# Four stage seams without a semaphore clear, earlier attention prologues, and another order of work in the middle's second phase

### What is the reference?

```python
x = x + L0_xattn(layernorm(x), ctx, ...)      # 16 heads, biases, masked keys
x = x + L0_ffn(layernorm(x), ...)             # 8 dense experts, top-2 gates
x = x + L1_xattn(layernorm(x), ctx, ...)      # 16 heads, masked keys
x = x + L1_ffn(layernorm(x), rhs)             # int8 product, row and column scales
x = x + L2_xattn(layernorm(x), ctx, ...)      # one head of width 256, layer norm of the result
x = x + L2_ffn(layernorm(x), ...)             # 8 routed experts, top 2 of 2 groups, silu(gate) * up, down
x = x + L3_xattn(layernorm(x), ctx, ...)      # 16 query heads, 4 key heads, rotary, relative bias
x = x + L3_ffn(layernorm(x), ...)             # 8 experts of capacity 320, overflow expert

# L2_ffn: the gate and the experts of the middle's second phase
scores = sigmoid(xf @ gate_weight.T)
topk_idx, topk_weight = top_2(scores + bias)  # within the two best groups
for e in range(8):
    y = y + where(topk_idx == e, topk_weight, 0).sum(-1) * (silu(xf @ gate_proj[e].T) * (xf @ up_proj[e].T) @ down_proj[e].T)
```

### What does the change do?

- Seams: `run_stage` no longer clears semaphores or meets at a barrier. `free_semaphores` does so twice: after attention 1 and after attn_gqa. The wait for the stores of the masked bias moves from the end of `moe0` to SyncE's part of attention 1.
- Attention prologues: VectorE takes the reciprocal of the deviations ahead of the value copy, and TensorE does the first tile's transposition and queries ahead of the value blocks.
- Middle, second phase: the transposes of the second half use two banks in turn; the four expert means are done in the order 1, 2, 3, 0, one behind the first ranks, two behind the second logits, and one behind the second ranks; the keys `gKB` are written by ScalarE (4 instructions with the scale in a prepared column) instead of VectorE (16); VectorE computes the slots of the first half before the variance, and the gates after the loop over blocks instead of before it; the first register loads of SyncE and TensorE are done earlier.

```diff
-def run_stage(c, stage, last=False):
-
+def run_stage(c, stage):
 
     with ExitStack() as c.stage_ctx:
-        c.stage_sems = []
         stage()
-    if not last:
-        c.nc.clear_and_free_semaphores(c.stage_sems)
-        c.nc.all_engine_barrier()
+
+
+def free_semaphores(c):
+
+    c.nc.clear_and_free_semaphores(c.stage_sems)
+    c.stage_sems = []
+    c.nc.all_engine_barrier()
...
     with nc.Block() as block:
+        @block.sync
+        def _(sp):
+            if n == 1:
+                for b in range(2):
+                    sp.wait_ge(c.masked_out[b], 16 * (NT // 2))
+
...
             dve_variance(c, chain, ve_ok)
+            dve.wait_ge(std_ok, 1)
+            nv.reciprocal(c.rstd[:, :], c.std[:, :]).then_inc(rstd_ok, 1)
             dve.wait_ge(w_in, 16 * n_in)
...
-            dve.wait_ge(std_ok, 1)
-            nv.reciprocal(c.rstd[:, :], c.std[:, :]).then_inc(rstd_ok, 1)
...
-            value_blocks()
             lnT(0, 0)
             queries(0, 0)
+            value_blocks()
             lnT(1, 1)
...
-            for b in range(2):
-                sp.wait_ge(masked_out[b], 16 * (NT // 2))
...
+WM_ORDER = (1, 2, 3, 0)
...
+    hmask_scaled = sb(c, "m2_hmask_scaled", [P, 2])
...
-    bank_rT, bank_y8, bank_xT, bank_pT = c.ps[0], c.ps[1], c.ps[2], c.ps[5][0:SK, 0:2 * P]
+    bank_rT, bank_y8, bank_pT = c.ps[0], c.ps[1], c.ps[5][0:SK, 0:2 * P]
+    bank_xT = lambda n: c.ps[4] if n >= NP + HALF // 2 and n % 2 else c.ps[2]
...
             sp.wait_ge(s["table_ok"], 1)
+            early = [sp.value_load(row0[0:1, b:b + 1], min_val=0, max_val=XROWS - P) for b in range(4)]
             sp.wait_ge(s["scat"], 16 * 2 * NT)
...
-                r0 = sp.value_load(row0[0:1, b:b + 1], min_val=0, max_val=XROWS - P)
+                r0 = early[b] if b < len(early) else sp.value_load(row0[0:1, b:b + 1], min_val=0, max_val=XROWS - P)
...
+            nv.tensor_scalar(hmask_scaled[:, :], c.hmask2[:, :], DH ** -0.5, None, ALU.mult).then_inc(s["hm_ok"], 1)
...
             value_stats(7)
+            slots(0)
             varianceB(1)
-            slots(0)
             inverse("B", 1)
...
-                    cols = slice(k * 512, (k + 1) * 512)
-                    nv.scalar_tensor_tensor(out=WGU[:, o, cols], in0=c.ps[4 + k][:, :], scalar=-1.0 / D, in1=WGU[:, o, cols],
+                    cols = slice(WM_ORDER[k] * 512, (WM_ORDER[k] + 1) * 512)
+                    nv.scalar_tensor_tensor(out=WGU[:, o, cols], in0=c.ps[4 + WM_ORDER[k]][:, :], scalar=-1.0 / D, in1=WGU[:, o, cols],
...
-            for b in range(B):
-                dve.wait_ge(s["krT_ps"], b + 1)
-                for g in range(G):
-                    for o in range(2):
-                        nv.tensor_scalar(c.gKB[:, b, g, o, :], bank_kT[b][:, g * SK:(g + 1) * SK],
-                                         c.hmask2[:, o:o + 1], DH ** -0.5, ALU.mult, ALU.mult)
...
-            for u in range(2):
-                e8 = lambda t: t[:, eights(u)].rearrange("p (i g) -> p i g", g=8)
-                chain(nv.tensor_tensor(e8(c.gates), e8(c.gates), e8(c.lg), ALU.mult))
...
                 if t >= 2:
                     result(t - 2)
+            for u in range(2):
+                e8 = lambda t: t[:, eights(u)].rearrange("p (i g) -> p i g", g=8)
+                chain(nv.tensor_tensor(e8(c.gates), e8(c.gates), e8(c.lg), ALU.mult))
...
             pT_copy(7)
+            pv_copy(7)
             sqrt("B", 1)
             xT_copy(NP + 4)
-            pv_copy(7)
...
+            act.wait_ge(s["hm_ok"], 1)
+            for b in range(B):
+                act.wait_ge(s["krT_ps"], b + 1)
+                for o in range(2):
+                    na.activation(c.gKB[:, b, :, o, :], bank_kT[b][:, 0:G * SK].rearrange("p (g k) -> p g k", k=SK), ACT.Identity,
+                                  scale=hmask_scaled[:, o:o + 1])
...
-                wait(pe, s["xT_ok"], 2 * n)
+                wait(pe, s["xT_ok"], 2 * (n - 1) if n > NP + HALF // 2 else 2 * n)
...
+            def expert_means(n):
+
+                k = WM_ORDER[n]
+                if n == 0:
+                    pe.wait_ge(s["w_in"], 16 * 5)
+                for o in range(KC):
+                    last = nt.matmul(c.ps[4 + k][:, :], c.ones[:, :], WGU[:, o, k * 512:(k + 1) * 512],
+                                     start=(o == 0), stop=(o == KC - 1))
+                last.then_inc(s["wm_ps"], 1)
...
             ranks(0)
+            expert_means(0)
             x_transpose(NP + 4)
...
             logits_back(1)
+            pe.wait_ge(s["pv_ok"], NP)
+            pe.wait_ge(s["stY"], NT)
+            expert_means(1)
+            expert_means(2)
             ranks(1)
-
-            pe.wait_ge(s["w_in"], 16 * 5)
-            for k in range(4):
-                for o in range(KC):
-                    last = nt.matmul(c.ps[4 + k][:, :], c.ones[:, :], WGU[:, o, k * 512:(k + 1) * 512],
-                                     start=(o == 0), stop=(o == KC - 1))
-                last.then_inc(s["wm_ps"], 1)
+            expert_means(3)
...
+            load_col = lambda t: pe.value_load(wcol[0:1, t:t + 1], min_val=0, max_val=7 * D)
+            cols = {t: load_col(t) for t in range(2)}
             transpose(0)
             transpose(1)
-            cols = {}
...
         run_stage(c, lambda: attn16(c, 1, False, HD ** -0.5, N_ATTN0 + N_ATTN1))
+        free_semaphores(c)
...
             run_stage(c, lambda: attn_gqa(c, d))
-        run_stage(c, lambda: moe3(c, d), True)
+        free_semaphores(c)
+        run_stage(c, lambda: moe3(c, d))
```

More of the change, by code:

```diff
@@ L724, in moe0 @@
     rel_in = [sem(c, f"m0_rel_in{j}") for j in range(2)]
-    masked_out = [sem(c, f"m0_masked_out{j}") for j in range(2)]
+    masked_out = c.masked_out
     row_in, row_ok, masked_ok = sem(c, "m0_row_in"), sem(c, "m0_row_ok"), sem(c, "m0_masked_ok")
@@ L985, in middle @@
              "hid_ok", "hT_ps", "hT_ok", "y_ps", "y_ok", "ne_ok", "idx_ok", "g_in", "k_ps", "vT_ps", "vT_ok", "kr_ok", "krT_ps", "vw_ps", "vwa_ok", "vwd_ok",
-             "vw_out", "pz_ok")
+             "vw_out", "pz_ok", "hm_ok")
     x_in = [sem(c, f"m_x_in{k}") for k in range(RING)]
@@ L1431, in _ @@
                     result(t - 2)
+            for u in range(2):
+                e8 = lambda t: t[:, eights(u)].rearrange("p (i g) -> p i g", g=8)
+                chain(nv.tensor_tensor(e8(c.gates), e8(c.gates), e8(c.lg), ALU.mult))
+                chain(nv.reduce_sum(gate[:, 0, half(u)], e8(c.gates), AX))
+                chain(nv.tensor_tensor(e8(c.lg2), e8(c.lg2), e8(c.lg), ALU.mult))
+                chain(nv.reduce_sum(gate[:, 1, half(u)], e8(c.lg2), AX))
+            chain(nv.tensor_tensor(c.m1[:, :], gate[:, 0, :], gate[:, 1, :], ALU.add))
+            chain(nv.tensor_scalar(c.m1[:, :], c.m1[:, :], 1e-20, None, ALU.add))
+            chain(nv.reciprocal(c.m1[:, :], c.m1[:, :]))
+            chain(nv.tensor_tensor(gate[:, :, :], gate[:, :, :], c.m1[:, :].unsqueeze(1).to_broadcast([P, 2, NT]), ALU.mult))
         @block.scalar
@@ L1453, in xT_copy @@
                 for i in range(2):
-                    na.activation(lnT_tile(c, 2 * p + i), bank_xT[:, i * D:(i + 1) * D].rearrange("p (k n) -> p k n", k=KC),
+                    na.activation(lnT_tile(c, 2 * p + i), bank_xT(n)[:, i * D:(i + 1) * D].rearrange("p (k n) -> p k n", k=KC),
                                   ACT.Copy).then_inc(s["xT_ok"], 1)
@@ L1637, in x_transpose @@
                         x0 = (2 * p + i) * XW + k * P
-                        last = nt.transpose(bank_xT[:, (i * KC + k) * P:(i * KC + k + 1) * P], c.x[:, x0:x0 + P], c.ident[:, :])
+                        last = nt.transpose(bank_xT(n)[:, (i * KC + k) * P:(i * KC + k + 1) * P], c.x[:, x0:x0 + P], c.ident[:, :])
                 last.then_inc(s["xT_ps"], 1)
@@ L1824, in hid_transpose @@
                 nt.transpose(c.ps[4 + b % 2][:, 0:P], hid[b % 2][:, :], c.ident[:, :]).then_inc(s["hT_ps"], 1)
+            load_col = lambda t: pe.value_load(wcol[0:1, t:t + 1], min_val=0, max_val=7 * D)
+            cols = {t: load_col(t) for t in range(2)}
             transpose(0)
             transpose(1)
-            cols = {}
             for t in range(NB2 + 2):
                 if t < NB2:
-                    cols[t] = pe.value_load(wcol[0:1, t:t + 1], min_val=0, max_val=7 * D)
+                    if t >= 2:
+                        cols[t] = load_col(t)
                     gate_up(t, cols[t])
@@ L2706, in build @@
         c.holes = nc.alloc_semaphore(name="holes")
+        c.masked_out = [nc.alloc_semaphore(name=f"masked_out{j}") for j in range(2)]
         c.xd2 = nc.dram_tensor("routed_rows", (XROWS, XW), F32, kind="Internal").ap()
```

### What does the profiler show before the change?

One profiled execution on the slowest core, in us unless ns is written; L12 is line 12 of the kernel. 1 busy time (PEld: TensorE's weight loads), 2 busy tenths in 40 slices (PEclk: granted clock), 3 DMA queues, 4 the chain that ended last, 5 costly groups with the idle time before them and its releaser, 6 DMA issues. The chain is left out here.

```text
span 1095.2 us, 17120 instructions
## 1 busy us (share of the span) xinstructions
PE 900.1 (82%) x5710; PEld 645.2 (59%) x5711; DVE 742.6 (68%) x1716; ACT 374.7 (34%) x851; POOL 383.3 (35%) x283
## 2 busy tenths in 40 slices
PE   3799979999789966846699379999999509999987
PEld 2677744444467755623388147777776407777777
DVE  5688858978578869767577379999886523243133
ACT  2466540000146547730355123334332302222212
POOL 0576503333356634236155223333333050111111
PEclk9899989999889997957799679999999858999989
DMA  5000079999200008012554541111110563524200
GB/s 167 1 1 0 1 225 296 298 320 324 98 1 1 0 6 248 1 49 93 159 150 139 179 143 47 47 49 58 56 47 1 185 235 111 182 97 148 86 11 18
DMA packets 87225, 117.14 MB, mean 107 GB/s; under 512 B 12432, under 2 KB 75917, under 8 KB 86749
## 3 DMA queue, kind: packets, MB, share of 16 engines
q1 hardware_dynamic: 74871, 85.62, 25.9%
q10 hardware_dynamic: 6960, 17.98, 5.0%
q0 software_dynamic: 5328, 12.70, 3.3%
HBM read 68.08 MB, written 50.16 MB: 108 GB/s over the span
## 5 line engine op out<-in xcount | busy, mean ns | idle before, releaser
L867 PE MATMUL psum<-m_W,lnT 128*128 128x512 f32 x256 | 114.2, 598 | 0.8 <-DVE acc L779 0.8
L345 POOL TENSOR_TENSOR prob<-prob,a_rden 128x1232 f32<-128x1232 f32 x32 | 72.0, 2250 | 81.8 <-DVE a_rden L417 81.8
L867 PEld LDWEIGHTS psum<-m_W,lnT 128*128 128x128 f32 x256 | 47.2, 190 | 59.1 <-issue 56.2
L2124 PE MATMUL psum<-g_VW,pT 128*128 128x256 f32 (+1 forms) x320 | 73.4, 384 | 1.6 <-ACT pT L2045 1.6
L2601 PE MATMUL psum<-x_xT,x_w 128*128 128x320 f32 x256 | 73.1, 445 | 1.5 <-DVE x_xT L2408 1.5
L852 POOL TENSOR_TENSOR m_masked<-m_rel,m_mrow 128x1232 f32<-128x1232 f32 x16 | 41.9, 2620 | 79.6 <-DMA masked_bias<-m_masked 62.3
L2279 POOL DMA_INDIRECT out_x<-x_yt,x_X x20 | 19.7, 986 | 141.3 <-DVE x_yt L2422 140.7
L2124 PEld LDWEIGHTS psum<-g_VW,pT 128*128 128x128 f32 (+1 forms) x320 | 59.5, 190 | 12.6 <-ACT pT L2045 5.1
L1884 POOL TENSOR_TENSOR g_qr<-g_t 128x1024 f32<-128x1024 f32 x16 | 37.9, 2371 | 80.0 <-DVE g_t L1952 80.0
L1887 POOL TENSOR_TENSOR prob<-prob,g_rden 128x1232 f32<-128x1232 f32 x16 | 36.0, 2250 | 83.9 <-DVE g_rden L1982 83.9
L2601 PEld LDWEIGHTS psum<-x_xT,x_w 128*128 128x128 f32 x256 | 49.8, 196 | 23.3 <-issue 4.8
(11 more groups left out here) (444 smaller groups left out, 2063.9 us busy)
## 6 DMA issues: line engine op xcount, KB each, us to landing
routed_rows<-hole SPq DMA_DIRECT2D x8, 2210.0 KB, 36.1
masked_bias<-m_masked ACTq DMA_DIRECT2D x16, 616.0 KB, 7.5
g_bias<-masked_bias SPq DMA_DIRECT2D x16, 616.0 KB, 3.7
x_w<-in_L_ffn_w SPq DMA_DIRECT2D x16, 512.0 KB, 4.5
x_w<-in_L_ffn_w SPq DMA_DIRECT2D x8, 1024.0 KB, 5.6
m_xb<-routed_rows SPq DMA_DIRECT2D x39, 130.0 KB, 2.1
m_rel<-in_rel_bias ACTq DMA_DIRECT2D x8, 616.0 KB, 10.7
expert_rows<-hole SPq DMA_DIRECT2D x1, 4680.0 KB, 35.6
```

The costliest lines, as they stand in the source:

```text
L345: nc.gpsimd.tensor_tensor(heads(c.prob[b]), heads(c.prob[b]), rden[b][:, :].unsqueeze(2).to_broadcast([P, H, SK]), ALU.mult).then_inc(norm ...
L867: last = nt.matmul(c.ps[p][:, :], c.lnT[b][:, k * P:(k + 1) * P], W[:, k, p * 512:(p + 1) * 512], start=(k == 0), stop=(k == KC - 1))
L2124: last = nt.matmul(bank_y[:, 0:D], c.pT[b][0:w, j * P:(j + 1) * P], VW[0:w, b, j, :], start=(j == 0), stop=(j == NB - 1))
```

### How long did it take before?

| what | before |
|---|---|
| time, median of 3 runs | 1087.17 us (1084.04 to 1089.96) |
| profiled execution: its time / its span | 1097.08 us / 1095.2 us |
| TensorE busy / weight loads | 900.1 us (82%) / 645.2 us (59%) |
| VectorE busy | 742.6 us (68%) |
| ScalarE busy | 374.7 us (34%) |
| GpSimd busy | 383.3 us (35%) |
| mean granted TensorE clock | 0.919 of full speed |
| stage starts in the trace | attention 0 at 19.96, moe0 at 142.75, attention 1 at 286.55, middle at 408.45, attn_gqa at 617.93, moe3 at 857.96 us |

### What was expected?

No single engine was taken to bound the kernel where the change acts, but chains of dependencies. Seams 3.6, prologues 4 and middle 3.5 us were summed to 11 us, giving about 1076 us, range 1067 to 1084.

### What happened to the run time?

New time over old: 0.9919, so faster.

Over 20 executions of each kernel, taken in turn, the median went from 1088.62 us to 1079.87 us (1075.47 to 1085.49). The ratio is 0.9919, 95% interval 0.9906 to 0.9932: 8.7 us faster.

A forecast was written before the change was run, and what follows sets the result against it.

The forecast's parts named there:

- Seams: Between stages: 2.0 us for a store wait and 0.4 us for each of four lost clears and barriers, 3.6 us.
- the wait on the masked-bias stores: Seam into the second attention: VectorE's 2.86 us gap, against about 0.9 us elsewhere, shrinks by 2.0 us.
- The four clears that fell away: At the seams: each lost clear and barrier was estimated to save 0.4 us.
- Prologues: Start of both attentions: first tile normalised some 4 us earlier, half counted, 2 us each, 4 us together.
- Middle: Second phase: slots and tables end about 1.5 us sooner, plus about 2 us for a shorter ScalarE wait; 3.5 us.
- a possible larger gain: Middle: first transposes could come 8 us earlier if ScalarE is waited on less; one chance in three, about 2 us.
- the end of the scatters: Middle: taken as the limit on the block loads' start, hiding most of the means' and keys' gain.
- the gain of the keys: Middle: VectorE loses 3.5 us of key copies, a gain mostly hidden behind the scatters.
- The wait of ScalarE: Middle: ScalarE resumes after 12.06 us; if shortened, first transposes come 8 us earlier, one chance in three.
- the way to the other side: Middle: ScalarE, keys first, meets its wait later, holding TensorE some 9 us longer; near 1090 us; slower 0.04.
- Expert means: Middle: the 9.25 us block moves into TensorE's idle stretches, its gain mostly hidden by the scatters' end.

### Why the prediction came out as it did

The change made the kernel 8.7 us faster (1088.62 to 1079.87 us), and the cause is three parts, each timed in a kernel with that part alone: the seams 2.6 us, the attention prologues 3.3 us, the middle's second phase 2.7 us. Their ratios multiply to 0.9921; the whole measured 0.9919. Each part is known to about 2 us, so this agreement is closer than the measurements can promise. The forecast was 11 us less, 1076 us in a range of 1067 to 1084: its sum was 2.3 us too large, two of its steps did not hold, and errors of opposite sign cancelled in part.

- **Seams (forecast 3.6 us, measured 2.6 us, interval 0.9 to 4.5).** The step that failed is the 2.0 us for the wait on the masked-bias stores. It was read from one seam of one execution, 2.86 us. Two other kernels that still had this wait in the same place, the one with the prologues alone and the one with the middle alone, took 0.90 and 0.91 us there, like any other seam: in them the stores no longer held it. The four clears that fell away gave more than the 0.4 us forecast for each: 0.5, 0.6 and 0.6 us of VectorE's idle time at the first three, and 1.0 us into attn_gqa, where the time from SyncE's first load of results to the first load of attn_gqa fell from 5.81 to 4.82 us. The two clears that are left cost 0.5 and 0.6 us more than before, which the forecast had put at nothing. The net of the traces is 1.6 us, inside the measured interval.
- **Prologues (forecast 4 us, measured 3.3 us, interval 1.3 to 5.3).** The step held. The reciprocal had waited 4 us behind the value copy, and the forecast counted half of that in each attention. A half and a third reached VectorE's first row maxima in the loop over tiles: they came 2.10 us earlier in attention 1 (11.21 instead of 13.31 us from the stage's start) and 1.33 us earlier in attention 0 (11.57 instead of 12.90 us), since the value blocks still run before the first scores. Of this, 1.4 to 1.6 us are left at the end of attention 1 (120.34 us long with the prologues alone, 121.73 with the middle alone, 121.91 before) and 1.6 us at the end of attention 0 (121.22 against 122.80 us): 3.0 to 3.2 us in the traces, 3.3 us in the time.
- **Middle (forecast 1.5 us, plus 2 us as one third of a possible larger gain; measured 2.7 us, interval 1.2 to 4.2).** The forecast took the end of the scatters as what lets the blocks start, and for the larger part that held: the first gate product comes 3 us earlier, 123.1 instead of 126.2 us after the stage's start, and 2.2 us of it are there at the last scatter already (109.3 instead of 111.5). Of these, 1.1 us come because the first slots are computed ahead of the variance, and most of the other 1.1 us because the scatters of the second half no longer wait for their slots (0.30 us of idle time before the first of them instead of 1.11). The forecast took the gain of the keys as mostly hidden behind the scatters, and yet 0.8 to 1.1 us were gained behind the last of them: with the keys by ScalarE, the later gates and the early register loads put back, the first gate product came 1.1 us later. Which of the three it was, no run separates.
- **The wait of ScalarE (forecast with one chance in three to bring the blocks 8 us earlier, and as the way to the other side, 9 us later and near 1090 us).** This step failed: the 12.06 us before ScalarE's first value copy belonged to that one execution and not to the order of the work. With the same order, the kernel with the seams alone had 3.66 us there and the one with the prologues alone 3.33 us; the copy started 105.9 and 106.0 us after the stage's start, against 116.9 us in that execution, and in none of the other six traces does a wait appear that the trace puts down to a remote releaser, as it did this one. Even so the first transposes came only 2 us later in that execution (126.9 against 124.9 us), not 8. The length of the wait alone says little: with the keys, gates and register loads put back, ScalarE idled 11.70 us before that copy, and it still started at 104.5 us. That 2 us had been set aside for this wait is why the middle's sum came out near the measured size: that is luck.
- **Expert means.** The 9.25 us block went into TensorE's idle stretches as forecast and takes 2.55 + 4.08 + 3.66 = 10.3 us there, 1 us more than in one block, without a visible price.

A part of the middle's gain may lie outside it. In the first 40 us of attn_gqa, TensorE's mean granted clock was 0.80 to 0.82 in the four traces of kernels with the middle changed in whole or in part, and 0.70 in the three with the old middle; the third load of a bias, the first inside the loop over tiles, came 28.4 to 29.6 us after that stage's start in the four and 30.1 to 30.6 us in the three, about 1.2 us earlier on average. Why the clock differs there stays open.

What stays open besides: the traces of the three kernels with both seams and prologues changed show attention stages 3.2 to 3.6 us shorter than before in five of six cases and 0.9 us in the sixth, while the prologues alone gave 1.4 to 1.6 us each. The difference is there at the maxima of the fifth tile already: in attention 1 they come 36.2 us after the start in two of these kernels and 38.6 us in the third, 38.0 us with the prologues alone and 39.3 to 39.5 us with the old prologue. The third is the sixth case, and its granted clock in that stage was 0.93, against 0.95 and 0.96 in the other two. The timed kernels show no such surplus (0.9921 against 0.9919).

### What carries over to other kernels?

Before a wait in a trace becomes a term of a forecast, see it in a second execution: one that is slower than all timed ones can carry waits that are no property of the kernel, and here two of them made up 4 of the 11 us. Compare when the instruction starts, and not only how long its engine idled before it. Where a chain feeds a serial queue (here 32 indirect scatters, one each 1.27 us), count from the producer's first result to the queue's last issue, and from there to the first work that depends on it: 2.2 us of the 3.1 us gained here lay in the first stretch and the rest in the second. Changes in separate stages added up here within what the measurements can tell, so time each alone and multiply the ratios.

### What did the runs show of the hardware?

- A seam with a clear of one stage's semaphores and a barrier left VectorE idle for 0.80 to 0.94 us (2.86 us at one seam of one execution), one without them for 0.30 to 0.31 us, and one that clears the semaphores of several stages for 1.42 to 1.49 us. That the longer time is the larger clear is inferred; it was 1.42 us for four stages and 1.48 to 1.49 us for two.
- The block loads do not start when the last scatter is issued. They came 6.1 to 7.1 us behind it in the three kernels that also have SyncE's early register loads, with the keys by ScalarE and the later gates, 8.6 to 9.9 us behind it in three kernels without these, and 3.5 us behind it in the profiled execution of the kernel before, the only one in which the value stores came later than the scatters. Neither the register loads nor the stores were changed alone, so their shares are not shown.
- Within a kernel the execution time went with TensorE's mean granted clock: of the 20 executions of the kernel after, the two at 0.930 took 1075.47 and 1077.11 us and those at 0.922 to 0.923 took 1083.88 to 1085.49 us, 7 to 10 us beside a difference of less than 0.01 in the clock, as much as the whole change. Between kernels it did not order the times: the prologues alone took 1087.34 us at a median clock of 0.9195, the middle alone 1087.61 us at 0.9305, and the kernel before 1089.86 us at 0.925. How much of each part's gain is clock was not separated.
